# Second linear attention: POOL's last decay products wait for the scaled keys, and the next tokens are transposed earlier

**Profiler page.** One profiled execution on the slowest core, in us unless ns is written; L12 is line 12 of the kernel. 1 busy time (PEld: TensorE's weight loads), 2 busy tenths in 40 slices (PEclk: granted clock), 3 DMA queues, 4 the chain that ended last, 5 costly groups with the idle time before them and its releaser, 6 DMA issues. The chain is left out here.

```text
span 2615.9 us, 36004 instructions
## 1 busy us (share of the span) xinstructions
PE 2154.6 (82%) x12208; PEld 1430.6 (55%) x12209; DVE 1744.0 (67%) x3419; ACT 797.0 (30%) x1303; POOL 557.0 (21%) x492
## 2 busy tenths in 40 slices
PE   2899996699999798609688786888887999975998
PEld 1566665556666543308555554555554555564665
DVE  1788875756665346897587877899985555664332
ACT  1455552111111238883133432121211222211121
POOL 6442200100010000000375663000001000034443
PEclk9899998999999899959888887999998999966999
DMA  2110002110111002360000001000003000040110
GB/s 53 27 26 17 14 1 73 36 33 16 33 25 24 0 0 89 129 218 1 1 1 0 0 0 37 1 0 0 0 0 128 16 8 16 16 124 21 48 51 14
DMA packets 64894, 84.96 MB, mean 32 GB/s; under 512 B 12328, under 2 KB 48968, under 8 KB 64820
## 3 DMA queue, kind: packets, MB, share of 16 engines
q1 hardware_dynamic: 55300, 67.94, 8.1%
q0 software_dynamic: 9520, 16.09, 2.4%
HBM read 55.12 MB, written 23.75 MB: 30 GB/s over the span
## 5 line engine op out<-in xcount | busy, mean ns | idle before, releaser
L284 PE MATMUL ps<-work,weights_b 128*128 128x512 f32 x896 | 420.1, 624 | 30.2 <-ACT work L270 18.3
L256 POOL TENSOR_TENSOR small<-small 128x4 f32<-128x4 f32 x67 | 68.2, 1018 | 1216.1 <-DVE small L245 1216.1
L284 PE MATMUL ps<-weights_b,work 128*128 128x256 f32 x1272 | 302.1, 391 | 23.7 <-ACT work L1186 6.4
L284 PEld LDWEIGHTS ps<-work,weights_b 128*128 128x128 f32 x896 | 177.0, 201 | 247.8 <-issue 223.8
L284 PE MATMUL ps<-work 128*128 128x352 f32 (+2 forms) x944 | 275.6, 444 | 42.8 <-ACT work L1156 25.6
L284 PEld LDWEIGHTS ps<-weights_b,work 128*128 128x128 f32 x1272 | 244.2, 195 | 73.6 <-issue 20.9
L284 PEld LDWEIGHTS ps<-work 128*128 128x128 f32 (+1 forms) x944 | 177.0, 196 | 131.2 <-issue 41.9
L284 PE MATMUL ps<-work,weights_a 128*128 128x512 f32 x384 | 172.3, 606 | 21.7 <-ACT work L270 21.0
L284 PE MATMUL ps<-weights_a,work 128*128 128x256 f32 (+1 forms) x384 | 90.9, 395 | 81.6 <-DVE work L1642 73.4
L1694 DVE TENSOR_TENSOR_SCAN work<-ps,work 128x512 f32<-128x512 f32 x128 | 148.8, 1206 | 6.8 <-PE ps L2297 4.7
L770 POOL TENSOR_TENSOR work<-work 128x512 f32<-128x512 f32 x96 | 119.5, 1271 | 69.9 <-ACT work L1082 56.0
(11 more groups left out here) (357 smaller groups left out, 3798.2 us busy)
## 6 DMA issues: line engine op xcount, KB each, us to landing
work<-w SPq DMA_DIRECT2D x28, 512.0 KB, 8.5
raw_up<-work SPq DMA_DIRECT2D x24, 512.0 KB, 2.6
work<-raw_up SPq DMA_DIRECT2D x24, 512.0 KB, 3.5
work<-work SPq DMA_DIRECT2D x64, 130.0 KB, 3.0
final_rows<-residual SPq DMA_DIRECT2D x8, 512.0 KB, 2.9
weights_b<-emb,small POOLq DMA_INDIRECT x128
weights_b<-l_in SPq DMA_DIRECT2D x1, 1024.0 KB, 7.2
weights_b<-l_out SPq DMA_DIRECT2D x2, 512.0 KB, 6.5
```

The lines of the kernel that those rows point to most:

```text
L256: pool.tensor_tensor(rstd, varb, minus_half, ALU.pow).then_inc(rstd_ready, 1)
L284: mm = pe.matmul(out_ap, w, x, start=(i == 0), stop=(i == len(pairs) - 1))
```

**Starting point.**

| what | us |
|---|---|
| time before, median of 3 (lowest, highest) | 2609.24 (2608.02, 2613.73) |
| profiled execution | 2617.71 |
| its span in the profile | 2615.9 |
| stretch 1315 to 1605 us of it, inside this stage | 290.00 |
| DVE busy in that stretch | 241.42 |
| PE busy in that stretch | 236.57 |
| POOL busy in that stretch | 194.25 |
| ACT busy in that stretch | 109.44 |

**Computes.**

```python
k = k / jnp.maximum(jnp.linalg.norm(k, axis=-1, keepdims=True), EPS)
k_bar = k.mean(axis=-1)
gamma = jax.nn.sigmoid(W_gamma * k_bar + b_gamma)
lam = jax.nn.sigmoid(W_lambda * k_bar + b_lambda)
rho = (1.0 - lam) * gamma
def step(S, inp):
    q_t, k_t, v_t, rho_t = inp
    r = rho_t[..., None, None]
    S = r * S + (1.0 - r) * jnp.einsum('bhv,bhk->bhvk', v_t, k_t)
    y_t = jnp.einsum('bhv,bhvk->bhk', q_t, S)
    return (S, y_t)
```

**Patch.** POOL waits, before it multiplies block 3, until DVE has written the scaled keys of group n + 1. PE transposes the normalized tokens of group n + 2 right after `rows_of_decays`, and no longer after `queries` of block 0; ACT copies them to XT ahead of the outputs of block 2. The transposes move to banks 7 and 4, ahead of block 0's products in those banks. In the last two groups there are no tokens to transpose, and the last has no wait on POOL.

```diff
--- before.py
+++ after.py
@@ -440,9 +440,9 @@
         l2h = fill.placed(kq + qv, 1)
         l2i = fill.placed(kq + [("rt", 5)] + xs(0) + fs(0), 1)
         early = xs(1) + fs(1) + [("w0", 5), ("w1", 6), ("y0", 7)] + xs(2) + fs(2) + [("y1", 5)] + xs(3) + fs(3)
-        onward = qv + [("rt", 5), ("y2", 6)] + xs(0) + fs(0)
-        l2 = fill.placed(early + onward + kq + [("y3", 5)], NG - 2)
-        l2y = fill.placed(early + onward + [("y3", 5)], 1)
+        onward, near = qv + [("rt", 5), ("y2", 6)], xs(0) + fs(0)
+        l2 = fill.placed(early + onward + [("xt0", 7), ("xt1", 4)] + near + [("k0", 7), ("k1", 4), ("y3", 5)], NG - 2)
+        l2y = fill.placed(early + onward + near + [("y3", 5)], 1)
         l2z = fill.placed(early + [("y2", 6), ("y3", 5)], 1)
         l2e = fill.stage(fill_names(("w", 2)), 1)
         WQ2, WV2, WO2, WK2 = cut(regionB, (KD, D), (KD, D), (KD, D), (KD, D))
@@ -780,6 +780,8 @@
                 decayed(st, g, 2)
                 if more2:
                     ln_rstd(pool, n + (N_L2 + 2))
+                if more:
+                    pool.wait_ge(keys_ready.sem, keys_ready.at(n + 1, 1))
                 decayed(st, g, 3)
                 if more:
                     decayed(st, g, 0)
@@ -1100,12 +1102,13 @@
                     gates(n + 1)
                     keep_values(st, g)
                     keep_rows(st, g)
-                keep_outputs(st, g, 2)
-                if more:
-                    keep_products(st, g, 0)
                 if more2:
                     for k in range(KD):
                         act.activation(XT[:, k, :], filled(act, st, f"xt{k}", g), ACT.Copy).then_inc(free(st, f"xt{k}"), 1)
+                keep_outputs(st, g, 2)
+                if more:
+                    keep_products(st, g, 0)
+                if more2:
                     keep_keys(st, g, n + 2, s)
                 keep_outputs(st, g, 3)
 
@@ -2326,6 +2329,9 @@
 
             def keys2(st, g, n):
                 transpose_xn(pe, st, g, n)
+                keys_out(st, g)
+
+            def keys_out(st, g):
                 for k in range(KD):
                     stored(pe, st, f"xt{k}", g)
                 tokens(pe, st, "k", g, XT, WK2)
@@ -2352,12 +2358,14 @@
                 if more:
                     queries_values(st, g)
                     rows_of_decays(st, g, n + 1)
+                if more2:
+                    transpose_xn(pe, st, g, n + (N_L2 + 2))
                 outputs2(st, g, 2, n, s, before)
                 if more:
                     decays(st, g, 0)
                     queries(st, g, 0)
                 if more2:
-                    keys2(st, g, n + (N_L2 + 2))
+                    keys_out(st, g)
                 outputs2(st, g, 3, n, s, before)
 
             pe.wait_ge(w_loaded[5], 16 * 6)
```

More of the change, by code:

```diff
@@ L1102, in linear @@
                     keep_rows(st, g)
+                if more2:
+                    for k in range(KD):
+                        act.activation(XT[:, k, :], filled(act, st, f"xt{k}", g), ACT.Copy).then_inc(free(st, f"xt{k}"), 1)
                 keep_outputs(st, g, 2)
@@ L1106, in linear @@
                 if more2:
-                    for k in range(KD):
-                        act.activation(XT[:, k, :], filled(act, st, f"xt{k}", g), ACT.Copy).then_inc(free(st, f"xt{k}"), 1)
                     keep_keys(st, g, n + 2, s)
```

**After the run.** Change in run time: -0.51%.

| kernel | median us (lowest, highest), runs |
|---|---|
| before | 2613.34 (2608.02, 2624.43), 8 |
| changed | 2601.93 (2597.26, 2604.1), 8 |

The ratio is 0.9949, with a 95% interval of 0.9931 to 0.9967: the change makes the kernel 0.5% faster, 11.4 us by the medians. The eight executions of the kernel before spread over 16.4 us, those of the changed one over 6.8 us. The profiled execution of the kernel before took 2617.71 us; that of the changed kernel took 2601.88 us, with a span of 2600.1 us.

What follows compares the result with a forecast made beforehand. The prediction took the stage to be bound by a loop between engines (DVE, PE, ACT). Seven turns at 2.7 us gave 19 us, with little from the transposes: 2609.2 - 19 = 2590 us, range 2582 to 2602.

Steps and rivals of the forecast that it cites:

- collide with POOL's products: In DVE's gates: POOL's block 3 products stretch three small instructions to 3.2 to 3.9 us, against about 0.7 us without POOL.
- the held products: POOL's block 3 products, 3.74 us, fall in POOL's idle time, as ACT's block 0 copies begin well over 3.74 us after the rates.
- The early transposes: Ahead of block 0's work on PE: 1.15 us moved there, gaining zero at full clock, perhaps half a microsecond at the lower.
- the term of 2.7 us a turn: From key norms to rates: gain counted per turn, with rates 2.5 to 3.5 us earlier and a limit of about 2.9 us.
- a cap: At PE's rows of rates: its 2.94 us wait for the rates limits the gain to about 2.9 us a turn.
- Seven equal turns: Over the stage's turns: seven have the collision and each gains 2.7 us, 19 us in all.

**Why the prediction was right in direction and too large in size.**

A turn is meant here from one row of decay rates on PE to the next, and the tail from the eighth row to the next stage. The gates are the five small DVE instructions between the key norms and ACT's sigmoids.

The main cause of the gain is that DVE and POOL no longer meet in the keys' gates: the way from the key norms to the rates became 10.08 us shorter in the seven turns, of 11.12 us that turns and tail gained together. With POOL's wait alone, the kernel took 2596.29 us, 0.9931 of before; with the transposes moved alone, 2613.29 us, 0.9997 of before; and with three useless POOL products put back beside the gates, the time went back to 2611.95 us, 0.9983 of before. The changed kernel took 2601.93 us, against 2613.34 us before, a ratio of 0.9949.

- The prediction read from stretched DVE instructions that they collide with POOL's products, and that was right. Before, the second of the gates' instructions (128x64 elements, two operands) took 1.19 us in the median, and the first once 3.81 us; after, each of the five took 0.22 to 0.23 us in every turn. The Trainium skill, page SBUF — State Buffer, section "SBUF: two separate sides", says that VectorE and GpSimd share a pair of ports, that whoever has it keeps it for the whole instruction, and that a VectorE instruction with two SBUF inputs contends for it when GpSimd's reads SBUF. The trace agrees: it was the ones with two SBUF inputs that grew with POOL's instruction, to 0.96 us beside products of 1.04 us and to 1.19 us beside those of 1.27 us, while the scans, with one input in PSUM, took 1.20 us in the median before and after.
- The prediction put the held products (POOL's of block 3, which now wait for the scaled keys) into idle time of POOL, and they cost nothing there, but its arithmetic does not show it. It said that ACT's copies for block 0 begin well over 3.74 us behind the rates; they began 1461.15 - 1457.61 = 3.54 us behind them, and the held products lie from 0.98 to 4.70 us behind the rates. With POOL's wait alone, POOL went from them straight on to block 0's products and ended those 8.48 us behind the rates, against 8.49 us before, since two of the three wait for DVE's scans anyway. The way from the rates to the key norms stayed at 11.6 us. Only in the tail did PE wait for the held products, 1.15 us.
- The early transposes were held to be worth nothing at full clock, and that was right: the keys' matmuls started 6.20 us behind the rates where they had started 6.23 us behind them, since they now wait for ACT's last copy out of the bank that they take. Turns one to six took 225.97 us with POOL's wait alone and 225.89 us with both.
- The step that failed is the term of 2.7 us a turn, in the sum of 7 turns at 2.7 us, 19 us. DVE's gates did become 19.06 us shorter in the seven turns, but only 10.08 us of it came through to the rates, as PE and ACT then ended last: DVE waited 4.4 us for ACT's sigmoids where it had waited 0.4 us, and PE took the rates up 3.1 us later in sum after DVE had written them. In turns three, five and six, where the way from the rates to the key norms was 11.6 us in both kernels, a turn gained 2.23, 2.29 and 1.69 us, 2.07 us in the mean.
- The 2.7 us were taken from one turn, in which PE stood 2.94 us for the rates, and this wait was called a cap. In the other turns it was 0.65 to 3.30 us, 13.11 us in all seven. It is no cap either: turn five ended on a wait of 1.34 us and gained 2.29 us, as PE's busy time in it fell from 33.10 to 31.54 us, with a clock of 0.91 and not 0.87.
- Seven equal turns were counted. In turn one the gates had hardly been stretched (1.30 us against 1.02 us), and it gained 0.29 us. In turn seven the gates became 3.75 us shorter and the way from the key norms to the rates 0.14 us longer.
- PE's clock was left out of the sum. Turn two gained 0.06 us: the rates came 1.72 us sooner behind the key norms, but the keys' matmuls ran in part at the lower clock, 5.41 us and not 3.72 us, and the way from the rates to the next key norms grew from 11.65 to 13.31 us. Turn four gained 6.03 us, of which 3.94 us are that way, on which the granted clock had been 0.67 and was now 1.00. Turn seven and the tail together took 77.87 us and not 76.40 us: nothing of the change's gain is left there.
- So the sum that was measured is 12.59 us in turns one to six, less 1.47 us in the rest: 11.12 us, with the medians 11.4 us apart. The measured time lay 0.07 us inside the upper end of the range, far less than the 6.8 us over which the changed kernel's executions spread: that it lay inside is luck. The forecast was also counted from 2609.24 us, the median of three executions, where eight gave 2613.34 us.

The changed kernel took 2601.93 us and the one with POOL's wait alone 2596.29 us, and what costs these 5 us is shown only in part. The tail, with the same matmuls, took 34.9 to 36.5 us where the granted clock was 0.81 to 0.85 (five kernels) and 40.2 to 41.5 us where it was 0.67 to 0.70 (the changed kernel twice, and one more). In the changed kernel PE waited 1.15 us for POOL's held products in the tail and went on at 1.2 GHz; with the wait alone it waited 1.74 us at the same place and went on at 2.4 GHz. The first row is of the changed kernel, the second of the one with the wait alone (32 matmuls each, 1.94 us at the lower level and 1.08 us at the upper one):

```profile
1559.95 1.94 PE L2316 MATMUL ps<-work 128*32 128x128 f32 x32 [1.15 <-POOL work L770]
```

```profile
1559.55 1.08 PE L2315 MATMUL ps<-work 128*32 128x128 f32 x32 [1.74 <-POOL work L770]
```

With the wait left out of the seventh turn alone, the changed kernel's tail took 34.92 us, at a clock of 0.85, and the kernel took 2595.53 us; with the wait left out of the seventh turn and the transposes in their old place, the tail took 41.49 us, at 0.67, and the kernel 2602.68 us. So neither the wait nor the transposes' place alone makes the tail slow. Which of PE's gaps in turn seven decide where its clock falls was not settled.

**What to carry to other kernels.**

Where a small two-operand DVE instruction lasts as long as the POOL instruction beside it, look for a place where POOL's work is not needed yet, and hold it until DVE's chain has passed; here one wait was worth 0.7%. Price it in several turns and not in one, and ask in each what ends last once DVE is faster: here DVE's part became 19.06 us shorter, and 10.08 us of it arrived, since ACT and PE were next. A wait of PE before the change was no bound on what a turn could gain. Moving PE's work to another place gains nothing if it then waits for the same copy; and when the engines' gaps move, PE's clock moves with them, so that a part of a change that is worth nothing by itself can still go with a loss: the wait alone gave 0.9931, the wait with the early transposes 0.9949.

**What the runs showed of the hardware that was not expected.**

- PE's clock came back the same in a second profile. The two profiled executions of the changed kernel agreed in each of the seven turns and the tail within 0.04 us, with the same granted clock to 0.01 in each, although the stage began 4.81 us later in one of them (first row of rates at 1291.76 and 1296.57 us). Its other executions took 2596.96 to 2604.10 us; the clock of their single turns is not on record.
- A DVE instruction can be held up behind more than one POOL instruction: L1660 took 3.81 us beside three POOL products of 3.74 us in all before the change, while in another turn each DVE instruction got its place behind one product (0.74, 1.20 and 1.30 us).
- Two kinds of POOL product of one size (128x512) differed in time: 1.27 us with two different operands and the result written over one of them, 1.04 us with the same tile of zeros as both operands and the result in a third place. Which of these differences counts was not tested.
